# Routed experts: one power on GpSimd for the inverse deviations of two blocks, and the last steps of a block one block later

**Profiler page.** One profiled execution on the slowest core, in us unless ns is written; L12 is line 12 of the kernel. 1 busy time (PEld: TensorE's weight loads), 2 busy tenths in 40 slices (PEclk: granted clock), 3 DMA queues, 4 the chain that ended last, 5 costly groups with the idle time before them and its releaser, 6 DMA issues. The chain is left out here.

```text
span 1445.9 us, 29065 instructions
## 1 busy us (share of the span) xinstructions
PE 1193.4 (83%) x8885; PEld 861.2 (60%) x8886; DVE 995.5 (69%) x2578; ACT 804.5 (56%) x1788; POOL 825.9 (57%) x1489
## 2 busy tenths in 40 slices
PE   2799999999999999999999408799888988888840
PEld 1455555555555555555555207698787877788740
DVE  4676676766666667667766198587766767677659
ACT  1265555555555555655556227687666766666620
POOL 1244455445545455545545491378888888888850
PEclk9999999999999999999999758899999999999975
DMA  3323432344234423442332150011111111111228
GB/s 80 116 75 117 117 114 78 115 117 119 80 108 117 118 81 108 117 124 89 94 110 61 37 167 0 22 37 43 41 38 40 40 40 38 40 42 40 42 70 306
DMA packets 141012, 120.67 MB, mean 83 GB/s; under 512 B 71016, under 2 KB 100976, under 8 KB 140912
## 3 DMA queue, kind: packets, MB, share of 16 engines
q1 hardware_dynamic: 129392, 96.33, 23.0%
q0 software_dynamic: 9216, 18.89, 4.7%
q10 hardware_dynamic: 2304, 4.20, 0.8%
HBM read 71.12 MB, written 48.23 MB: 83 GB/s over the span
## 5 line engine op out<-in xcount | busy, mean ns | idle before, releaser
L471 ACT ACTIVATE probs<-st 128x384 f32<-128x384 f32 (+1 forms) x768 | 392.4, 525 | 311.6 <-PE st L382 309.6
L530 DVE TENSOR_REDUCE neg_max<-sa 128x2 fp32r<-128x1024 f32 (+3 forms) x384 | 398.2, 1039 | 201.1 <-PE sa L369 200.1
L311 POOL TENSOR_SCALAR_AFFINE_SELECT probs<-probs 128x128 f32<-128x128 f32 (+1 forms) x768 | 247.5, 331 | 324.4 <-ACT probs L471 321.0
L382 PE MATMUL st<-q_stack,k_pad 128*128 128x256 f32 (+2 forms) x1024 | 347.4, 396 | 23.5 <-DMA q_stack<-max_scratch 21.5
L382 PEld LDWEIGHTS st<-q_stack,k_pad 128*128 128x128 f32 x1024 | 172.3, 189 | 163.1 <-ACT probs L471 101.5
L365 PE MATMUL sa<-k_pad,q_stack 128*128 128x256 f32 (+2 forms) x1024 | 236.4, 333 | 9.5 <-DMA k_pad<-k_scratch 6.1
L999 POOL DMA_INDIRECT xg<-xn_scratch,from_row x144 | 168.6, 1171 | 93.4 <-DVE from_row L1142 50.6
L395 PE MATMUL pv<-probs,v_aug 128*32 128x512 f32 (+3 forms) x2048 | 190.3, 444 | 2.6 <-DVE o_t L543 2.5
L1012 POOL DMA_INDIRECT y_scratch<-z,to_row x144 | 164.0, 1139 | 35.9 <-issue 35.6
L1046 PE MATMUL up<-xt_hi,w_cur 128*128 128x256 f32 x576 | 172.2, 299 | 3.7 <-ACT xt_hi L1107 2.8
L365 PEld LDWEIGHTS sa<-k_pad,q_stack 128*128 128x128 f32 x1024 | 161.0, 191 | 23.3 <-issue 6.7
(11 more groups left out here) (175 smaller groups left out, 1600.6 us busy)
## 6 DMA issues: line engine op xcount, KB each, us to landing
q_stack<-q_scratch SPq DMA_DIRECT2D x64, 256.0 KB, 2.8
k_pad<-k_scratch SPq DMA_DIRECT2D x256, 64.0 KB, 2.5
q_scratch<-q_hi SPq DMA_DIRECT2D x16, 512.0 KB, 3.1
k_scratch<-k_hi SPq DMA_DIRECT2D x16, 512.0 KB, 3.7
y<-y_scratch SPq DMA_DIRECT2D x16, 512.0 KB, 5.5
q_scratch<-q_lo SPq DMA_DIRECT2D x17, 256.0 KB, 3.6
k_scratch<-k_lo SPq DMA_DIRECT2D x17, 256.0 KB, 4.2
x_row<-L_attn_x SPq DMA_DIRECT2D x16, 256.0 KB, 3.1
```

Source lines behind the costliest of these rows:

```text
L311: pool.affine_select(out=blk, in_=blk, compare_op=ALU.is_ge, fill=0.0, base=0, pattern=[[0, w], [1, P]], channel_multiplier=-1).then_inc(m ...
L382: last = nc.tensor.matmul(st[:, t % 2, at:at + w], k_pad[:, G * g + j, kk * P:(kk + 1) * P], q_stack[:, g, S - w:S], start=True, stop=True)
L471: nc.scalar.activation(probs[:, n % 2, j, lo:lo + w], st[:, k % 2, at:at + w], ACT.Exp).then_inc(exp_done, 1)
L530: V.tensor_reduce(neg_max[:, n % 2, heads[0]:heads[-1] + 1, i], scores[:, :, 0:(i + 1) * P], AX.X, ALU.max, negate=True).then_inc(sa_read, 1)
```

**Starting point.**

- median of 3 runs: 1450.52 us (1446.19 to 1450.8)
- the profiled execution's own time: 1447.68 us
- its span in the profile: 1445.9 us
- first gather of the expert stage, end of the last scatter: 921.83 us, 1398.54 us
- powers in the expert stage: 72; the second starts at 947.49 us, the 67th at 1372.62 us
- time from power to power, around 988 us: 985.24 to 991.39: 6.15 us
- time from power to power, around 1207 us: 1203.44 to 1210.16: 6.72 us
- busy in 1200 to 1250 us (50 us): PE 43.16, DVE 34.45, ACT 33.74, POOL 41.56 us
- granted clock of TensorE there: 1.00

**Computes.**

```python
def _expert_ffn(xf, Wi_e, bi_e, Wg_e, bg_e, Wo_e, bo_e, g_e, b_e):
    h = gelu(xf @ Wi_e + bi_e) * sigmoid(xf @ Wg_e + bg_e)
    r = xf + (h @ Wo_e + bo_e)
    mu = jnp.mean(r, axis=-1, keepdims=True)
    var = jnp.mean(jnp.square(r - mu), axis=-1, keepdims=True)
    return (r - mu) * jax.lax.rsqrt(var + EPS) * g_e + b_e
...
probs = softmax(xf @ Wr + br);  topw, topi = top_k(probs, 2);  topw = topw / sum(topw)
out = sum over the two chosen experts of topw * expert(xf)
x = x + out
```

**Change tried.** Before, GpSimd took one power of 128x2 numbers in each round, for block s - 2. Now it takes none at even blocks, and at odd blocks one power of 128x4 numbers, for that block and the one before it. Scale, shift, scatter and the fetch of gamma and beta have one more round of lag, so that the power of a pair lies ahead of them. The number of rounds of each of these lists grows by one.

```diff
             def deviation(s, u):
-                pool.wait_ge(ve_done, s + 1)
-                r = u % NR
-                pool.tensor_tensor(inv_dev[:, r, :], inv_dev[:, r, :], minus_half[:, 0:2],
-                                   ALU.pow).then_inc(dev_done, 1)
+
+                if u % 2:
+                    pool.wait_ge(ve_done, s + 1)
+                    both = inv_dev[:, u % NR - 1:u % NR + 1, :]
+                    pool.tensor_tensor(both, both, minus_half[:, 0:4].rearrange("p (b h) -> p b h", b=2),
+                                       ALU.pow).then_inc(dev_done, 2)
...
-            stages(pool, [(2, deviation), (3, scatter), (-4, gather)])
+            stages(pool, [(2, deviation), (4, scatter), (-4, gather)])
...
-            stages(pe, [(0, up_projections), (0, load_expert), (1, down), (-2, transpose_x), (2, gamma_beta)])
+            stages(pe, [(0, up_projections), (0, load_expert), (1, down), (-2, transpose_x), (3, gamma_beta)])
...
                 dve.wait_ge(z_chain, s + 1)
-                dve.wait_ge(dev_done, s + 1)
+                dve.wait_ge(dev_done, s - u % 2 + 2)
...
-            stages(dve, [(-1, copy_weights), (3, scale), (-5, take_rows), (2, mean_and_variance), (3, shift),
+            stages(dve, [(-1, copy_weights), (4, scale), (-5, take_rows), (2, mean_and_variance), (4, shift),
                          (2, add_epsilon), (0, product), (-2, load_expert), (1, residual), (-2, low_x),
                          (1, statistics)])
```

**After the run.** New time over old: 0.9826, so faster.

The changed kernel takes 1424.74 us (median of 10 runs, 1421.92 to 1432.79) against 1450.3 us before (median of 10, 1446.19 to 1458.32): the ratio is 0.9826, with a 95% interval of 0.98 to 0.9851. It is 25.6 us faster.

What follows compares the result with a forecast made beforehand. GpSimd was taken to pace the expert stage, with TensorE behind it. From 1450.5 us, 13 us less for the powers and 2 us more at the stage's end gave 1439.5 us, range 1426 to 1451.

Steps and rivals of the forecast that it cites:

- That GpSimd paces the expert stage: Expert stage: GpSimd runs with only fixed gaps, 6.54 us a round on average; TensorE, busy 5.8 us, waits for gathered rows.
- The price of the powers: GpSimd's powers: 0.66 us saved in every second round, about 0.25 us back in the others; 13 us over 65 rounds.
- That a shorter wait of VectorE gives nothing: VectorE waits for the power 25.0 us in 100; a shorter wait gives TensorE nothing while the gathers pace it.
- That collisions would stay as frequent on average: GpSimd's gathers stretched by VectorE's copies: left outside the sum; more stretching would give 1457 us, fewer collisions 1428 us.
- The end of the stage: End of the expert stage: the last power has six scatters behind it instead of four, estimated 2 us lost.

**Why the prediction fell short.**

**That GpSimd paces the expert stage: right.** Before and after, it issues transfers and powers with almost nothing but fixed gaps of 0.2 to 0.3 us between them, and TensorE waits for its gathers. It does not do so in each round, as the prediction read the row, but 10 times in 100 us, which are about 15 rounds. The stage became 27.7 us shorter. That is what GpSimd's row adds up to: 16.2 us less in powers, 18.5 us less in gathers and scatters, 7.0 us more idle time ahead of scatters and powers.

**The price of the powers: right.** The sum had 13 us for 36 powers of four columns instead of 72 of two, with 1013 ns for one of four; it took 1078 ns. The powers' busy time fell by 16.2 us (55.0 to 38.8 us), and the gaps of 0.3 instead of 0.2 us in 36 rounds take 3.6 us of that back, which leaves 12.6 us. In the changed kernel with the one power split in two again, the kernel took 12 us more (ratio to before 0.9911 instead of 0.9826).

**That a shorter wait of VectorE gives nothing: this step failed, and it is the main cause of the measured gain.** The prediction said that a shorter wait of VectorE for the power gives nothing while the gathers pace TensorE, and left the gathers and scatters as long as they were. Before, VectorE waited up to 2.1 us, in 59 of 72 rounds and 107.6 us in all, for GpSimd's newest power before it could go on with its shift. The change moves the shift a round later, and that alone, with a power in every round as before, gave a ratio of 0.9814, no less gain than the whole change. With the lag kept and only that wait put back, the ratio was 1.0003. What became shorter is GpSimd's own transfers: gathers and scatters took 332.6 us before, 302.9 us with the lag alone and 330.7 us with the wait put back. The wait fixed VectorE's program against GpSimd's. In the kernel before, from the timeline of VectorE:

```profile
1204.28 0.60 DVE L1185 SCALAR_TENSOR_TENSOR z<-z,inv_dev,gb_ps 128x128 f32<-128x128 f32 x2 [2.12 <-POOL inv_dev L1006]
...
1204.87 1.28 DVE L1130 SCALAR_TENSOR_TENSOR hid<-gate,gelu 128x512 f32<-128x512 f32 x2
...
1207.26 0.42 DVE L1121 CAST w_cur<-wg_hi 128x512 fp32r x1
1207.60 0.42 DVE L1122 CAST w_cur<-wg_lo 128x512 fp32r x1
...
1208.52 0.36 DVE L1142 COPY from_row<-table 128x2 int32 x1
```

GpSimd in the same stretch, the second scatter of the round and its first gather:

```profile
1205.72 1.28 POOL L1012 DMA_INDIRECT y_scratch<-z,to_row  x1 [0.30 <-issue]
1207.31 1.58 POOL L999 DMA_INDIRECT xg<-xn_scratch,from_row  x1 [0.30 <-issue]
```

The power ends at 1204.18 us and lets VectorE go. The second scatter then starts while VectorE's product runs, and takes 1.28 us. VectorE's first weight copy starts 0.05 us before GpSimd's first gather, and that gather takes 1.58 us, to 1208.89 us. This repeats in most rounds, since both engines go on from the end of the same power: 44 of 144 gathers took over 1.4 us, 41 of them in such rounds, where an undisturbed one takes 0.94 to 0.99 us. With the lag alone, VectorE goes by TensorE and ScalarE instead:

```profile
1208.92 0.69 DVE L1130 SCALAR_TENSOR_TENSOR hid<-gate,gelu 128x512 f32<-128x512 f32 x1 [0.33 <-ACT gate L1100]
...
1211.17 0.42 DVE L1137 TENSOR_TENSOR xt_lo<-xt_ps,xt_hi 128x256 fp32r<-128x256 f32 x1 [0.88 <-ACT xt_hi L1107]
...
1211.97 0.42 DVE L1121 CAST w_cur<-wg_hi 128x512 fp32r x1
1212.30 0.42 DVE L1122 CAST w_cur<-wg_lo 128x512 fp32r x1
```

GpSimd's part of the same kernel:

```profile
1209.38 1.17 POOL L1012 DMA_INDIRECT y_scratch<-z,to_row  x1 [0.20 <-issue]
1210.85 0.97 POOL L1012 DMA_INDIRECT y_scratch<-z,to_row  x1 [0.30 <-issue]
1212.12 1.11 POOL L999 DMA_INDIRECT xg<-xn_scratch,from_row  x1 [0.30 <-issue]
```

The weight copies still fall on a gather, but the first of them starts 0.15 us ahead of it, and the gather takes 1.11 us. Only 4 gathers took over 1.4 us. Without the weight copies the kernel before was 1.7% faster and its mean gather fell from 1171 to 990 ns, which shows that these copies stretch its gathers.

The traces of all eight kernels (before, changed, and the six tried beside them) say what the length depends on. A gather that starts while a weight copy runs ends 0.82 to 0.89 us after the end of that copy or of the one behind it (all but 2 of 244). In the kernel before it was the end of the second for 41 of the 44 gathers that start in the first copy, as in the rows above (1208.02 to 1208.89 us). With the lag alone it was the end of the first for 35 of 36, again as in the rows above (1212.39 to 1213.23 us). So a shift of 0.1 us between the two engines takes the gather from 1.58 to 1.11 us. The same goes for VectorE's product: a gather or scatter that starts while it runs ends 0.85 us (median of 458) after the end of the product. Of the second scatters in 50 rounds 49 started in a product before, with 1.27 us on average, and 2 with the lag alone, with 0.98 us. No run leaves the product out, so its part rests on these rows and not on an experiment.

The Trainium skill, "SBUF — State Buffer", section "SBUF: two separate sides", says that VectorE and GpSimd share a pair of ports under an exclusive lock, and that a VectorE copy of fp32 within SBUF keeps GpSimd from writing the descriptors of its DMAs. The measurement with the copies left out agrees for the gathers (1171 to 990 ns on average); that the collision in these rounds comes to about 0.6 us (1.57 against 0.97) is this kernel's number.

**That collisions would stay as frequent on average: this term was mis-sized.** The prediction had named the stretched gathers, and that the two engines would meet elsewhere, but gave it no sign and put it outside the sum, on the ground that it might go either way. It could have been given one: the trace before showed the stretch locked to the wait (a gather of 1.57 us in 41 of the 55 rounds from 995 us on, in the rows above after a wait of 2.1 us on the power), and a lock that the change opens in every second round is more likely to get better than worse. The term that the sum put at nothing measured 18.5 us: gathers and scatters took 332.6 us before and 314.1 us after. That is more than the 14.6 us by which the kernel beat the forecast of 11 us; new waits of GpSimd for VectorE, 3.4 us, take most of the rest.

**Where the pairing's own gain is.** The lag alone and lag with pairing end at the same time (ratios 0.9814 and 0.9826), though the powers take 19.2 us less of GpSimd's time with pairing (58.0 to 38.8 us). It is given back, 11.2 us in longer gathers and scatters and 6.9 us in idle time between GpSimd's instructions: taking the powers of two blocks at once leaves VectorE's wait in every second round (32.2 us in 28 waits, none with the lag alone), and in such rounds the stretched gather and scatter stay (18 gathers over 1.4 us against 4, and 314.1 us of both kinds of transfer against 302.9 us). With one more round of lag, which takes this last wait away, the ratio was 0.9757, and the transfers took 298.9 us. By the ratios this kernel is 8 us faster than the one with the lag alone. That the pairing pays once no wait is left is made likely by this, but the interval (0.9687 to 0.9826) overlaps that of the lag alone (0.9763 to 0.9866), so it is not shown.

**The end of the stage: about right.** The estimate was 2 us lost; from the last pair of gathers to the end of the last scatter it took 28.2 us before and 30.3 us after.

**What to carry to other kernels.**

An idle time on an engine off the critical path can cost nothing as idle time and still set the pace, because the wait that ends it decides when that engine's next work falls on the engine that does pace. When the same instruction of the pacing engine shows two lengths in the trace (here 0.97 and 1.57 us), look at what the other engine does in the long ones, and at what ties the two together: a change that loosens the tie is worth the stretch, on top of what it removes. Before merging work so that it comes in every second round, see that its reader lies far enough behind for both halves; here one more round of lag for the reader brought the ratio from 0.9826 to 0.9757, though the two intervals overlap.

**What the runs showed of the hardware.**

- A gather of 128 rows by indirect DMA held GpSimd for 0.94 us with VectorE idle. In the traces of all eight kernels, 193 gathers that started before VectorE's weight copies of 128x512 (0.42 us each) took 1.00 us on average, 0.94 to 1.14. Of 244 that started while one of the two copies ran, all but 2 ended 0.82 to 0.89 us after the end of a copy. Which of the two decided the length: 121 that ended after the second took 1.56 to 1.58 us, and all of them had started 0.04 to 0.06 us after the first; 35 that had started 0.07 to 0.2 us after the first all took 1.07 to 1.22 us.
- VectorE's small copy of the row numbers for the gathers (128x2, `from_row`) took 0.36 us instead of 0.16 us beside such a long gather. It is not needed for the long gather: with the two powers taken in every second round, a gather at 1351.95 us took 1.57 us with no such copy near.
- A gather or scatter that started while VectorE's product of two SBUF operands (128x512, 0.69 us) ran or within 0.01 us of its start, with 0.15 us or more of it left, ended 0.82 to 0.94 us after the product's end in 441 of 458 cases. The long scatters of the kernel before are of this kind (59 of the 72 second ones), and the weight copies are not their cause: the mean scatter was 1139 ns with and without them. That the product is the cause is read from these rows; no run left it out.
- A power of 128x4 on GpSimd took 1078 ns and one of 128x2 764 ns, so one of four columns saves 0.45 us over two of two.
